# A state-space stage walked batch by batch, with its decays in PSUM, its convolution and projections on TensorE and later batches prepared inside the loop

**Profiler page.** One profiled execution on the slowest core, in us unless ns is written; L12 is line 12 of the kernel. 1 busy time (PEld: TensorE's weight loads), 2 busy tenths in 40 slices (PEclk: granted clock), 3 DMA queues, 4 the chain that ended last, 5 costly groups with the idle time before them and its releaser, 6 DMA issues.

```text
span 2042.8 us, 24703 instructions
## 1 busy us (share of the span) xinstructions
PE 1750.9 (86%) x8787; PEld 1104.1 (54%) x8806; DVE 1535.0 (75%) x2489; ACT 1335.6 (65%) x2125; POOL 659.5 (32%) x735
## 2 busy tenths in 40 slices
PE   7999799889898889998678888997577677888998
PEld 5888466656666547886333334783122223333786
DVE  6888687777778757887777754885899777773786
ACT  6999577676866778997366666555644436666554
POOL 1444211011111112445244421322599525433131
PEclk9999899999999988999889898998799879998999
DMA  3221000000000002221000000200000000000110
GB/s 98 78 69 64 19 19 1 19 19 19 19 0 19 11 11 74 68 73 47 1 1 1 1 1 1 89 26 0 10 3 34 0 1 1 1 1 1 62 53 21
DMA packets 23770, 52.89 MB, mean 26 GB/s; under 512 B 2336, under 2 KB 6816, under 8 KB 23648
## 3 DMA queue, kind: packets, MB, share of 16 engines
q1 hardware_dynamic: 23648, 51.30, 7.9%
HBM read 49.66 MB, written 1.64 MB: 25 GB/s over the span
## 4 chain that ended last, share of the span: by engine, by line
PE 57%; DVE 21%; ACT 16%; issue 4%; POOL 1%; DMA 1%; SPq 0%; POOLq 0%; DVEq 0%; ACTq 0%
PE ps L557 9%; PE ps L559 9%; PE ps L558 9%; DVE arena L2003 5%; DVE arena L1719 4%; PE ps L1338 3%; PE ps L1369 3%; PE ps L786 3%; PE ps L789 3%; PE ps L787 3%; ACT arena L1510 2%; ACT arena L1459 2%; PE ps L1327 2%; DVE arena L1994 1%; PE ps L1357 1%
## 5 line engine op out<-in xcount | busy, mean ns | idle before, releaser
L668 DVE TENSOR_TENSOR hid_lo<-arena,hid_hi 128x512 fp32r<-128x512 f32 x384 | 340.2, 899 | 67.6 <-ACT arena L617 65.5
L1719 DVE TENSOR_REDUCE arena<-ps 128x1 f32<-128x512 f32 (+3 forms) x352 | 215.8, 640 | 59.2 <-PE ps L1342 53.6
L1510 ACT ACTIVATE arena<-ps 128x1024 f32<-128x1024 f32 (+3 forms) x256 | 167.9, 703 | 107.3 <-PE ps L1357 106.7
L557 PE MATMUL ps<-x_hi,w_hi 128*128 128x512 f32 x512 | 209.1, 408 | 2.7 <-DVE arena L760 2.7
L558 PE MATMUL ps<-x_lo,w_hi 128*128 128x512 f32 x512 | 203.7, 398 | 0.0
L559 PE MATMUL ps<-x_hi,w_lo 128*128 128x512 f32 x512 | 203.4, 397 | 0.0
L614 ACT ACTIVATE hid_hi<-ps,wslot 128x512 fp32r<-128x512 f32 x256 | 177.1, 692 | 34.1 <-PE ps L559 6.3
L1625 POOL TENSOR_SCALAR_AFFINE_SELECT arena<-arena 128x256 f32<-128x256 f32 x256 | 109.9, 435 | 229.5 <-ACT arena L1510 226.6
L1338 PE MATMUL ps<-arena 128*128 128x128 bf16 (+3 forms) x498 | 130.4, 325 | 55.1 <-DVE arena L1719 24.5
L617 ACT ACTIVATE arena<-ps,wslot 128x512 f32<-128x512 f32 x256 | 175.1, 684 | 0.0
L638 POOL TENSOR_TENSOR x<-x,arena 128x512 f32<-128x512 f32 x64 | 108.3, 1696 | 146.1 <-DVE arena L629 146.1
(11 more groups left out here) (316 smaller groups left out, 4252.2 us busy)
## 6 DMA issues: line engine op xcount, KB each, us to landing
arena<-gates_dram SPq DMA_DIRECT2D x96, 256.0 KB, 3.6
wslot<-pack_a SPq DMA_DIRECT2D x16, 514.5 KB, 3.7
wslot<-pack_b SPq DMA_DIRECT2D x8, 900.5 KB, 4.6
wslot<-pack_c SPq DMA_DIRECT2D x8, 768.0 KB, 4.2
res<-x_in SPq DMA_DIRECT2D x4, 256.0 KB, 4.8
out_dram<-res SPq DMA_DIRECT2D x4, 256.0 KB, 2.9
con<-consts_dram SPq DMA_DIRECT2D x1, 559.0 KB, 3.8
bc_dram<-arena SPq DMA_DIRECT2D x1, 384.0 KB, 3.2
```

Of the source, the lines that this page charges most:

```text
L557: pe.matmul(ps[:, bank, :], w1, hi, start=start, stop=False)
L668: dve.tensor_tensor(hid_lo[item % 2][:, k, :], hid32[:, k, :], hid_hi[item % 2][:, k, :].bitcast(F32), ALU.subtract).then_inc(S["hid_ok"], 1)
L1510: act.activation(pt[:, u % NPT, :, 0:n], ps[:, 2 * r:2 * r + 2, 0:n], ACT.Exp, scale=SCALE).then_inc(S["exp_ok"], 1)
L1719: dve.tensor_reduce(neg_max[:, i, heads[0]:heads[-1] + 1:step], ps[:, bank, 0:len(heads) * keys].rearrange("p (m k) -> p m k", k=keys), AX ...
```

**Old kernel.**

- measured, median of 3 runs: 2045.94 us (2044.2 to 2047.36)
- span of the profiled execution: 2042.8 us, 24703 instructions
- busy PE / PEld: 1750.9 us (86%) / 1104.1 us (54%)
- busy DVE / ACT / POOL: 1535.0 us (75%) / 1335.6 us (65%) / 659.5 us (32%)
- 1480.00 to 1520.00, inside the 64 rounds: busy PE / DVE / ACT / POOL: 28.86 / 40.00 / 20.24 / 40.00 us of 40.00, clock 1.00
- 1400.00 to 1420.00, start of stage D: busy PE / DVE / ACT / POOL: 10.53 / 13.41 / 9.71 / 6.92 us of 20.00, clock 0.67
- L2003 (the scan) on the chain that ended last: 5% of the span

**Task.**

```python
x = x + _L1_attn_ref(_layernorm(x, axis=-1), ...)      # stage D
...
xp = jnp.pad(x, ((0, 0), (1, 1), (0, 0)))
u = xp[:, :-2] * conv_w[0] + xp[:, 1:-1] * conv_w[1] + xp[:, 2:] * conv_w[2]
u = jax.nn.silu(u)
BC = u @ W_bc + b_bc
Bcoeff, Ccoeff = jnp.split(BC, 2, axis=-1)             # 16 states each
A = -jnp.exp(A_log)
dt = jax.nn.softplus((u @ W_dt + b_dt) @ W_dtp + b_dtp)
y = _ssm_chunked_scan(x, A, Bcoeff, Ccoeff, dt)
return y + x * Dcoeff
# the scan, for each channel d and state n, along the 512 tokens of a batch:
#   h = exp(A[d,n] dt) * h + B[n] x dt ;  y = sum over n of C[n] h
```

**Patch.** Only stage D is changed. The 64 rounds are ordered batch by batch, with 16 states in each; buffers of products, states and C rows are rings of four, and the decay of each round is a 512-column exponential written to one of two PSUM banks, which the scan reads. The convolution is three accumulating fp32 matmuls with diagonal matrices. B, C and the input of dt come from one 128-column projection that repeats B and C three times over the partitions; the three bf16 parts stay in SBUF, and a bf16 selection matrix for each row replaces the trip through DRAM. Only batch 0 is fully prepared before the rounds: from the projection on, batches 1 to 3 are prepared inside them, at fixed rounds k of the batch before, and each sum is added to x five rounds after its batch ends. The layer norm's steps are interleaved over the batches. The core of the diff (removed lines inside the four functions are left out; they stand above):

```diff
         dt_s, dtx = xc, sq
-        da = view(0, 2, NB, SEQ)
-        db = view(4096, 2, NB, SEQ)
-        hst = view(8192, 2, NB, SEQ)
-        ch = view(12288, 2, NB, SEQ)
-        bc_row = view16(21504, 2, 2, NB, SEQ)
-        c_s, b_s = view(16640, 2, SEQ), view(17664, 2, SEQ)
-        bc_s = view(0, NB, SEQ)[0:2 * NSTATE]
-        bc16 = view16(12288, 3, NB, SEQ)[0:2 * NSTATE]
-        t1_s = view(2048, NB, SEQ)[0:DT_RANK]
-        soft_a, soft_e, soft_l, soft_r = view(4096, NB, SEQ), view(6144, NB, SEQ), view(8192, NB, SEQ), view(10240, NB, SEQ)
-        a_neg = view(16384, NSTATE)
-        diag_d = view(16400, P)
-
-        names = """consts_in params_in x_in0 x_in1 x_in2 x_in3 w_in0 w_in1 gates_out x_out bc_out bc_in0 bc_in1 lg_read lg_early lg_part x_tr x_cp
+        RING = 4
+        db, hst, ch, c_s = (view(2048 * i, RING, SEQ) for i in range(4))
+        bc_s = view(8192, NB, SEQ)
+        bc16 = view16(10240, NB, SEQ)
+        bc_low = view(11264, NB, SEQ)
+        row_pick = view16(13312, 2 * NSTATE, P)
+        soft_a, soft_e, soft_l, soft_r = (view(15360 + 2048 * i, NB, SEQ) for i in range(4))
+        a_neg = view(23552, NSTATE)
+        diag_d = view(23568, P)
+        diag_w = view(23696, 3, P)
...
+        ROUNDS = NB * NSTATE
+        def sum_bank(t):
+            return 4 + t % 2
+        def pe_ssm(pe, c, ready):
+            n = 4 * c["ln"]
+            def mean(t):
+                ready(pe, t)
+                pe.matmul(ps[:, t, :], mean_w, x[:, t, :], start=True, stop=True).then_inc(S["ln_mean"], 1)
+            def var(t):
+                pe.wait_ge(S["ln_sq"], n + t + 1)
+                pe.matmul(ps[:, 4 + t, :], mean_w, sq[:, t, :], start=True, stop=True).then_inc(S["ln_var"], 1)
+            def conv(t):
+                pe.wait_ge(S["ln_out"], n + t + 1)
+                pe.matmul(ps[:, t, :], diag_w[:, 1], ha[:, t, :], start=True, stop=False, skip_group_check=True)
+                pe.matmul(ps[:, t, 1:SEQ], diag_w[:, 0], ha[:, t, 0:SEQ - 1], start=False, stop=False,
+                          skip_group_check=True)
+                pe.matmul(ps[:, t, 0:SEQ - 1], diag_w[:, 2], ha[:, t, 1:SEQ], start=False, stop=True,
+                          skip_group_check=True).then_inc(S["conv_mm"], 1)
+            def rows(t):
                 pe.wait_ge(S["u_ok"], t + 1)
...
+                if t >= 2:
+                    pe.wait_ge(S["x_ok"], 4 * c["x_upd"] + t - 1)
+                pe.matmul(ps[:, sum_bank(t), :], pcol("w_all"), hb[:, t, :], start=True, stop=True).then_inc(S["bc_mm"], 1)
+            def steps(t):
                 pe.wait_ge(S["bc_ok"], t + 1)
...
+                dt = slice(2 * NSTATE, 2 * NSTATE + DT_RANK)
+                pe.matmul(ps[:, sum_bank(t), :], pcol("w_dtp")[dt], bc_s[dt, t, :], start=True,
+                          stop=True).then_inc(S["z_mm"], 1)
+            def direct(t):
+                pe.wait_ge(S["z_act"], t + 1)
+                pe.matmul(ps[:, sum_bank(t), :], diag_d, ha[:, t, :], start=True, stop=False, skip_group_check=True)
+            mean(0)
+            mean(1)
+            mean(2)
+            var(0)
+            mean(3)
+            var(1)
+            var(2)
+            pe.wait_ge(S["diag_ok"], 4)
+            conv(0)
+            var(3)
+            for t in range(1, NB):
+                conv(t)
+            rows(0)
+            steps(0)
+            direct(0)
+            pe.wait_ge(S["pick_ok"], 1)
+            pe.wait_ge(S["u_ok"], NB)
             def b_row(u):
...
+                t, k = u // NSTATE, u % NSTATE
+                if k == 0:
+                    pe.wait_ge(S["bc_split"], t + 1)
                 if u >= 2:
                     pe.wait_ge(S["b_free"], u - 1)
...
+                pe.matmul(ps[:, u % 2, :], row_pick[:, k, :], bc16[:, t, :], start=True, stop=True).then_inc(S["bb_mm"], 1)
             def c_row(u):
...
+                t, k = u // NSTATE, u % NSTATE
                 if u >= 2:
                     pe.wait_ge(S["cc_ok"], u - 1)
...
+                pe.matmul(ps[:, 2 + u % 2, :], row_pick[:, NSTATE + k, :], bc16[:, t, :], start=True,
                           stop=True).then_inc(S["cr_mm"], 1)
             def sums(u):
...
+                t, k = u // NSTATE, u % NSTATE
                 pe.wait_ge(S["ch_ok"], u + 1)
...
+                pe.matmul(ps[:, sum_bank(t), :], ident, ch[:, u % RING, :], start=False, stop=(k == NSTATE - 1),
                           skip_group_check=True).then_inc(S["sum_mm"], 1)
...
+            for u in range(ROUNDS + 3):
+                t, k = u // NSTATE, u % NSTATE
                 if u < ROUNDS:
                     b_row(u)
...
+                    c_row(u)
+                if u >= 3:
+                    sums(u - 3)
+                if t + 1 < NB:
+                    if k == 5:
+                        rows(t + 1)
+                    elif k == 7:
+                        steps(t + 1)
+                    elif k == 12:
+                        direct(t + 1)
         def act_ssm(act, c):
+            n = 4 * c["ln"]
+            act.preload_act_table_set("natural_log_exp_and_others")
             act.activation(a_neg, pcol("a_log"), ACT.Exp).then_inc(S["a_exp"], 1)
...
+            def square(t):
+                act.wait_ge(S["ln_xc"], n + t + 1)
+                act.activation(sq[:, t, :], xc[:, t, :], ACT.Square).then_inc(S["ln_sq"], 1)
+            def root(t):
+                act.wait_ge(S["ln_var"], n + t + 1)
+                act.activation(rstd[:, t, :], ps[:, 4 + t, :], ACT.Ln, bias=eps).then_inc(S["ln_log"], 1)
+                act.wait_ge(S["ln_log"], n + t + 1)
+                act.activation(rstd[:, t, :], rstd[:, t, :], ACT.Exp, scale=-0.5).then_inc(S["ln_rs"], 1)
+            def biased(t):
                 act.wait_ge(S["bc_mm"], t + 1)
...
+                act.activation(bc_s[:, t, :], ps[:, sum_bank(t), :], ACT.Identity,
+                               bias=pcol("b_all")).then_inc(S["bc_ok"], 1)
+            def high(t):
                 act.wait_ge(S["bc_ok"], t + 1)
...
+                act.activation(bc16[:, t, :], bc_s[:, t, :], ACT.Copy).then_inc(S["bc_part1"], 1)
+            def middle(t):
                 act.wait_ge(S["bc_rest"], t + 1)
...
+                act.activation(bc16[64:P, t, :], bc_low[64:P, t, :], ACT.Copy).then_inc(S["bc_part2"], 1)
+            def soft_parts(t):
                 act.wait_ge(S["z_mm"], t + 1)
...
+                act.activation(soft_a[:, t, :], ps[:, sum_bank(t), :], ACT.Abs, bias=pcol("b_dtp")).then_inc(S["soft_abs"], 1)
+                act.activation(soft_r[:, t, :], ps[:, sum_bank(t), :], ACT.Relu, bias=pcol("b_dtp")).then_inc(S["z_act"], 1)
+                act.wait_ge(S["soft_abs"], t + 1)
                 act.activation(soft_e[:, t, :], soft_a[:, t, :], ACT.Exp, scale=-1.0).then_inc(S["soft_exp"], 1)
...
+            def soft_log(t):
                 act.wait_ge(S["soft_u"], t + 1)
                 act.activation(soft_l[:, t, :], soft_a[:, t, :], ACT.Ln).then_inc(S["soft_log"], 1)
...
+            def decay(u):
+                t, k = u // NSTATE, u % NSTATE
+                if k == 0:
+                    act.wait_ge(S["dt_ok"], t + 1)
+                if u >= 2:
+                    act.wait_ge(S["scan_ok"], u - 1)
+                act.activation(ps[:, 6 + u % 2, :], dt_s[:, t, :], ACT.Exp, scale=a_neg[:, k:k + 1]).then_inc(S["da_ok"], 1)
             def c_copy(u):
                 act.wait_ge(S["cr_mm"], u + 1)
...
+                if u >= RING:
+                    act.wait_ge(S["ch_ok"], u - RING + 1)
+                act.activation(c_s[:, u % RING, :], ps[:, 2 + u % 2, :], ACT.Copy).then_inc(S["cc_ok"], 1)
+            square(0)
+            square(1)
+            root(0)
+            square(2)
+            root(1)
+            square(3)
+            root(2)
+            root(3)
+            for t in range(NB):
+                act.wait_ge(S["conv_mm"], t + 1)
+                act.activation(hb[:, t, :], ps[:, t, :], ACT.Silu).then_inc(S["u_ok"], 1)
+            act.preload_act_table_set("natural_log_exp_and_others")
+            soft_parts(0)
+            soft_log(0)
+            act.wait_ge(S["a_ok"], 1)
+            decay(0)
+            decay(1)
+            for u in range(ROUNDS):
+                t, k = u // NSTATE, u % NSTATE
                 c_copy(u)
...
+                if u + 2 < ROUNDS:
+                    decay(u + 2)
+                if t + 1 < NB:
+                    if k == 6:
+                        biased(t + 1)
+                        high(t + 1)
+                    elif k == 8:
+                        soft_parts(t + 1)
+                    elif k == 9:
+                        middle(t + 1)
+                    elif k == 10:
+                        soft_log(t + 1)
         def dve_ssm(dve, c):
...
+            n = 4 * c["ln"]
+            for k in range(3):
+                dve.tensor_scalar(diag_w[:, k], ident, pcol("conv_d")[:, k:k + 1], None, ALU.mult).then_inc(S["diag_ok"], 1)
```

(175 more changed lines are left out.)

44 lines of the change are left out of this document (9 added, 35 removed).

**Estimate beforehand.** The prediction took VectorE and GpSimd together to bound the 64 rounds. Preparation 23 us less, loop 2 us more (138 us) and tail 2 us less gave a net gain of 23 us: 2023 us, range 2006 to 2038.

**Outcome.** The kernel needs nearly the same time, 0.48% less.

The changed kernel takes 2038.99 us (median of 20 runs, 2032.2 to 2050.82) against 2046.39 us (median of 20, 2038.82 to 2061.52): a ratio of 0.9952, 95% interval 0.9936 to 0.9968, so it is faster by about half a per cent. The prediction was 2023 us with a range of 2006 to 2038. The medians alone stand at 0.9964. The profiled spans are 2037.9 and 2042.8 us. Outside stage D the two traces do the same work, and yet that rest took 1851.8 us after and 1848.1 us before, so the spans differ by 4.9 us where stage D differs by 8.6. So parts of stage D are compared from trace to trace, and whole kernels by their medians, with a few us of doubt.

The account below looks back on a forecast made before the run.

Parts of the forecast that it names:

- Two SBUF operands in the scan make VectorE and GpSimd delay each other, and a decay in PSUM ends that.: In the 64 rounds: with decays in PSUM, scans near 1.22 us, GpSimd near 1.3 us, rounds of 1.71 us.
- The rounds alone come to 109 us.: In the loop: 64 rounds of 1.71 us make 109 us instead of 136, before any preparation inside them.
- Seven VectorE operations for each of three batches, 12 us.: Inside the loop: preparing three batches brings seven VectorE operations each, about 4 us a batch, 12 us in all.
- VectorE waits 5.4 us a batch inside the loop, 16 us in all.: Inside the loop: VectorE waits at rounds 8, 9 and 11 for preparation on other engines, 5.4 us a batch, 16 in all.
- The waits for the exponential of softplus: At round 9 of a batch: VectorE waits for a decay and three activations, 2.4 us.
- the row of B that TensorE makes for a round: At round 8: VectorE waits for it behind the step projection, which needs decay, biased copy and matmul (0.6 + 0.6 + 0.86 + 0.3 us).
- The waits for the logarithm: At round 11 of a batch: VectorE waits for a logarithm, 0.6 us.
- The stretch before the first scan, 29.5 us.: Preparation ahead of the rounds: layer norm statistics, convolution, projections and single operations take 29.5 us instead of 52.7, removing 23 us.
- The tail loses 2 us.: After the rounds: with one sum to add and a shorter last product, the tail loses 2 us.
- The strongest way to the other side: In the rounds: scan and GpSimd still stretch each other, rounds stay 2.12 us, loop 26 us more, 2049 us; slower given 0.07.

**Why the prediction was right in direction and wrong in size.**

The main cause of the outcome: the change takes 20.4 us from the stretch before the first scan (52.7 to 32.3 us) and makes the scans of the 64 rounds 1.21 instead of 1.64 us long, but it puts 37 us of preparation for batches 1 to 3 between the scans, 24.6 us of it waiting, so that the loop is 14.4 us longer than before. Of the 20.4 us, 17.3 are that same preparation, moved out of the stretch. With that preparation left out the loop took 113.1 instead of 150.4 us and the kernel 2003.36 us; with it ahead of the rounds the stretch took 49.6 us, the loop 112.3 us and the kernel 2027.98 us; the kernel before beside them took 2048.75 us. The net is 8.6 us in stage D of the traces and 0.9952 in time, where 23 us had been forecast: faster was right, and the time lay 1 us above the range.

- *Two SBUF operands in the scan make VectorE and GpSimd delay each other, and a decay in PSUM ends that.* Right. Scans went from a median of 1.64 to 1.21 us and GpSimd's products from 2.18 to 1.27 us, and undisturbed rounds from 2.15 to 1.71 us. With the decays put back in SBUF alone, scans took 1.98 us and the kernel 2081.06 us (ratio 1.0159 to the kernel before). The Trainium skill's page "SBUF — State Buffer", section "Who interferes with whom", says that a VectorE instruction with two SBUF inputs contends with a GpSimd instruction that reads SBUF, and one with at most one SBUF input, outside the two-port performance modes, does not. The traces agree: with the decays in PSUM the scans stayed between 1.19 and 1.22 us, and VectorE's product, with one operand in PSUM, had a median of 0.66 us before and after.
- *The rounds alone come to 109 us.* Right: with no preparation between them they took 113.1 us, in which the three adds to x are about 1.8 us and VectorE waits 2.2 us.
- *Seven VectorE operations for each of three batches, 12 us.* A little low. A batch brings six preparing operations and one add to x. Of the 37.3 us of preparation, 24.6 us are the difference in VectorE's waits (26.8 less 2.2), and 12.7 us are left for the eighteen preparing operations; with 1.8 us of adds that is 14.5 us.
- *VectorE waits 5.4 us a batch inside the loop, 16 us in all.* This is the step that failed, as the term was mis-sized: VectorE waited 26.8 us. The waits for the exponential of softplus (7.4 us in three) were right. Once a batch the row of B that TensorE makes for a round stands in its queue behind the next batch's step projection (the matmul that gives the input of dt). These waits were taken at 2.4 us each and were 2.9, 3.7 and 4.0 us. The later two were longer as TensorE had dropped to 1.2 GHz: in the second, the projection took 1.75 instead of 1.12 us and the row 0.61 instead of 0.39 us. The low clock also left 1.8 us of waits in the rounds that follow. The waits for the logarithm were 2.6 instead of 1.8 us. Two kinds were not foreseen at all: twice 1.5 us where the first projection of batches 2 and 3 waits for an add to x that VectorE makes at the same round, so that TensorE waits for VectorE and then VectorE for TensorE, and 1.5 us at the low clock in the first rounds. With the same operations queued at other rounds the waits fell to 7.1 us, the loop to 135.4 us and the kernel to 2026.56 us, so at least 15.0 of the 37.3 us came from the place in the queues and not from the amount of work.
- *The stretch before the first scan, 29.5 us.* It was 32.3 us, 2.8 us off. The twelve convolution matmuls took the 0.86 us each that were expected. One thing that the sum lacked stands in the timeline: for 4.02 us from 1399.80 us VectorE scales three diagonal matrices ahead of the first layer norm step, while the first mean lies ready. The second scaling took 3.63 us of it and the other two 0.28 and 0.27 us, and GpSimd's copy ran beside the second (from 1399.95 us, 3.60 us). That the copy is what slowed it was not tested.
- *The tail loses 2 us.* It lost 2.6 us.

The misses add up: 12.4 us in the loop (150.4 against 138; 10.8 us too few in the waits are most of it) and 2.8 us before it, less 0.6 us in the tail, are 14.6 us, and 23 less 8.6 is 14.4. The strongest way to the other side, that scan and product would still delay each other, did not come about.

**What to carry to other kernels.**

Work that is moved into a loop is charged by where it stands in each engine's in-order queue: follow the chain from the last result that it needs, engine by engine, to the loop's own next instruction behind it, and put at least a round between any two links, one operation a round on an engine with little slack. That brought the preparation here from 37 to 22 us of loop. Such a chain can also be cheaper ahead of the loop, where it is pipelined over the batches: 17 us there, though the kernel times of the two remedies, 2026.56 and 2027.98 us, cannot be told apart. And a scan or product on VectorE whose second operand sits in PSUM leaves GpSimd alone: scans were 0.43 us shorter than in the kernel before, and the loop 35.2 us shorter than with the decays of the changed kernel put back in SBUF.

**What the runs showed of the hardware.**

- Contention of two instructions depends on which starts first and on whether the other already waits. In the kernel before, with GpSimd always behind, rounds were 2.15 us, scans 1.64 us and products 2.18 us; with the decays of the changed kernel put back in SBUF, where each product starts after its scan has ended, rounds were 2.48 us, scans 1.98 us and products 1.27 us, as if the scan had hardly moved while the product ran. The page "SBUF — State Buffer" of the Trainium skill, section "SBUF: two separate sides", calls the shared pair an exclusive lock held for the whole instruction, with the loser blocked: 2.48 us is the sum that this gives, and the 2.15 us of before are 0.33 us less than it. By the same rule a scan that starts 0.37 us after a product of 1.27 us would take 2.11 us (an estimate, 0.90 us of blocking and 1.21 us alone); it took 1.98 us. Where the 0.33 us and the 0.13 us come from was not tested.
- It is not the scan alone: a VectorE operation with two SBUF operands took 1.64 us instead of 0.69 us when it started 0.2 to 0.5 us after a GpSimd product.
- In the changed kernel TensorE was at 1.2 GHz (granted clock 0.50) from 1488 to 1494 us, after it had been busy for 0.22 of the 2 us from 1484 us, and had run at 2.4 GHz before. So a stall that another engine causes can make the matmuls behind it slower as well. It need not: TensorE stood idle for the same 2.59 us in the preparation of batch 1 (busy for 1.41 of the 4 us from 1444 us), and the granted clock stayed at 1.00. What decides between the two was not tested.
